# The projection weights of an attention block move from the sync queue to ScalarE's queue

## What was changed

The three weight loads leave the list of the sync engine, so that the load of the second chunk stands right behind the first. ScalarE issues them at the head of its program, behind a wait for the first half of the first chunk. Sizes, layouts and semaphores are those of before.

```diff
             for i in range(2):
                 rows = x[i * CH // 2:(i + 1) * CH // 2, :].rearrange("(t p) d -> p t d", p=P)
                 sp.dma_start(x_sb[:, 0, i, :].rearrange("p (b d) -> p b d", d=D), rows).then_inc((x_in[0], S["x_rest"])[i], 16)
-            sp.dma_start(wk_sb[:, :, :], wk.rearrange("(c p) n -> p c n", p=P)).then_inc(S["wk_in"], 16)
-            sp.dma_start(wq_sb[:, :, :], wq.rearrange("(c p) n -> p c n", p=P)).then_inc(S["wq_in"], 16)
-            sp.dma_start(wv_sb[:, :, :], wv.rearrange("(c p) n -> p c n", p=P)).then_inc(S["wv_in"], 16)
             load_x(1)
             load_turns(0)
             sp.dma_start(const_sb[:, :], consts).then_inc(S["const_in"], 16)
...
         @block.scalar
         def _(act):
+            act.wait_ge(x_in[0], 16)
+            act.dma_start(wk_sb[:, :, :], wk.rearrange("(c p) n -> p c n", p=P)).then_inc(S["wk_in"], 16)
+            act.dma_start(wq_sb[:, :, :], wq.rearrange("(c p) n -> p c n", p=P)).then_inc(S["wq_in"], 16)
+            act.dma_start(wv_sb[:, :, :], wv.rearrange("(c p) n -> p c n", p=P)).then_inc(S["wv_in"], 16)
+
             def full(job):
```

## The computation

```
xn  = layernorm(x)                                   # x: 2 x 2048 x 256, no scale or shift
q   = rope((xn @ wq).reshape(B, S, 16, 16))          # wq: 256 x 256
k   = rope((xn @ wk).reshape(B, S, 4, 16))           # wk: 256 x 64, shared by 4 heads each
v   =      (xn @ wv).reshape(B, S, 4, 16)            # wv: 256 x 64
a   = softmax(causal(q k^T / 4)) v                   # 16 heads
f   = real(ifft(fft(xn) @ (w_real + i w_imag))) + bias
out = x + a @ wo + f
```

## Where the time went without the edit

| | before |
|---|---|
| time, median of 3 runs | 151.55 us (151.44 to 152.8) |
| the profiled execution, span of the slowest core (core 0) | 149.0 us |
| spans of the other seven cores | 147.4 to 147.9 us |
| busy share: TensorE, VectorE, ScalarE, GpSimd | 95%, 74%, 68%, 43% |
| core 0, 16 to 18 us: granted TensorE clock | 0.50 of full |
| core 2, the same stretch | 1.00 |
| core 0, share of the 16 DMA engines, 2 to 4, 4 to 6, 6 to 8, 8 to 10 us | 0.88, 0.57, 0.87, 0.97 |
| issue to landing: wk, wq, wv | 3.7, 5.7, 5.7 us |
| issue to landing: half of the first chunk; a whole chunk (medians) | 3.0 us; 8.0 us |

### One profiled run, no edit

One profiled execution on the slowest core, in us unless ns is written; L12 is line 12 of the kernel. 1 busy time (PEld: TensorE's weight loads), 2 busy tenths in 40 slices (PEclk: granted clock), 3 DMA queues, 4 the chain that ended last, 5 costly groups with the idle time before them and its releaser, 6 DMA issues.

```text
span 149.0 us, 4912 instructions; the slowest of 8 cores (147.4 to 149.0 us)
## 1 busy us (share of the span) xinstructions
PE 141.1 (95%) x2052; PEld 99.1 (66%) x2052; DVE 110.2 (74%) x167; ACT 101.3 (68%) x203; POOL 63.7 (43%) x116
## 2 busy tenths in 40 slices
PE   5997998999999999999999999999999999999981
PEld 5953485776666676676676576666766777677750
DVE  2646979999989997999998999965999971120021
ACT  3025366732939877885786955997887898999900
POOL 7812150569996999447007500192047010470000
PEclk9999599999999999999999999999999999999999
DMA  4799999400000000000000001000100000010001
GB/s 138 172 255 295 292 276 319 117 4 2 2 5 2 4 4 2 4 0 4 0 7 0 4 0 36 5 7 0 37 4 0 4 4 2 4 37 4 4 0 35
DMA packets 7077, 7.81 MB, mean 52 GB/s; under 512 B 1040, under 2 KB 5776, under 8 KB 7056
## 3 DMA queue, kind: packets, MB, share of 16 engines
q1 hardware_dynamic: 7056, 7.51, 17.8%
HBM read 6.92 MB, written 0.52 MB: 50 GB/s over the span
## 4 chain that ended last, share of the span: by engine, by line
PE 81%; DVE 6%; DMA 5%; issue 2%; ACT 2%; SPq 2%; POOL 1%; DVEq 0%; POOLq 0%
PE psO L885 23%; PE ps L837 15%; PE ps L853 12%; PE ps L868 5%; DMA x_sb<-x_keys 5%; PE ps L939 3%; PE ps L762 3%; PE ps L930 3%; PE ps L747 2%; PE ps L767 2%; PE ps L900 2%; PE ps L840 1%; PE ps L808 1%; PE ps L919 1%; PE ps L909 1%
## 5 line engine op out<-in xcount | busy, mean ns | idle before, releaser
L663 DVE TENSOR_REDUCE pmax<-ps 128x2 f32<-128x1024 f32 (+1 forms) x64 | 71.0, 1154 | 4.0 <-PE ps L837 2.1
L837 PE MATMUL ps<-k_st,q_st 64*128 64x512 f32 (+3 forms) x160 | 34.9, 428 | 0.7 <-ACT q_st L516 0.6
L853 PE MATMUL ps<-q_st,k_st 64*128 64x512 f32 (+3 forms) x108 | 26.6, 398 | 0.0
L532 ACT ACTIVATE prob<-ps 128x512 f32<-128x512 f32 (+3 forms) x44 | 21.4, 535 | 5.4 <-PE ps L853 4.9
L837 PEld LDWEIGHTS ps<-k_st,q_st 64*128 64x128 f32 x160 | 16.3, 186 | 8.1 <-issue 3.1
L532 ACT ACTIVATE x_sb<-ps 128x512 f32<-128x512 f32 (+3 forms) x36 | 17.4, 548 | 2.3 <-PE ps L853 2.1
L885 PE MATMUL psO<-prob,v_sb 128*17 128x128 f32 (+3 forms) x576 | 18.4, 265 | 0.0
L853 PEld LDWEIGHTS ps<-q_st,k_st 64*128 64x128 f32 x108 | 14.3, 185 | 4.5 <-issue 1.4
L885 PEld LDWEIGHTS psO<-prob,v_sb 128*17 128x17 f32 x576 | 13.2, 97 | 5.7 <-issue 3.4
L448 POOL TENSOR_SCALAR x_sb<-x_sb 128x256 f32<-128x256 f32 x12 | 4.8, 402 | 25.4 <-ACT x_sb L532 19.9
L540 ACT ACTIVATE prob<-ps 128x1024 f32<-128x1024 f32 x14 | 14.2, 1036 | 1.9 <-PE ps L868 1.9
(11 more groups left out here) (94 smaller groups left out, 249.4 us busy)
## 6 DMA issues: line engine op xcount, KB each, us to landing
x_sb<-x_keys SPq DMA_DIRECT2D x3, 512.0 KB, 8.0
turns<-rope SPq DMA_DIRECT2D x4, 256.0 KB, 6.2
turns<-rope SPq DMA_DIRECT2D x8, 128.0 KB, 6.8
w<-w_freq SPq DMA_DIRECT2D x1, 516.0 KB, 7.9
x_sb<-x_keys SPq DMA_DIRECT2D x2, 256.0 KB, 3.0
dft_sb<-dft SPq DMA_DIRECT2D x1, 512.0 KB, 8.1
xo<-x_own SPq DMA_DIRECT2D x1, 512.0 KB, 9.8
out_rows<-xo SPq DMA_DIRECT2D x4, 128.0 KB, 1.7
```

Source lines behind the costliest of these rows:

```text
L532: nc.scalar.activation(prob_slot(g)[:, h, 0:w], bank[:, 0:w], ACT.Exp).then_inc(S["s_free"], 1)
L663: nc.vector.reduce_max(flat[:, :, at], two[:, :, 0:w], AX.X).then_inc(S["a_free"], 1)
L837: last = mm(two[:, h, at:at + w], q_st[half(h), p, b * CT + t, :, :].rearrange("j r q -> j (r q)"), k_st[half(h), p, first:first + w], sta ...
L853: mm(bank[:, 0:R * w], k_st[half(h), p, t * P:(t + 1) * P], q_st[half(h), p, b * CT + s0 // QT:(b + 1) * CT, :, :].rearrange("j t r q -> j ...
```

## Expected

TensorE is nine tenths busy over most of the span, so only idle time before about 24 us can be won: 1.5 us at best, about 0.2 where other cores set it, 0.8 taken; predicted 150.7 us, 149.5 to 152.0.

## Timing with the edit

New time over old: 1.028, so slower.

The change makes the kernel slower: 155.75 us (median; 154.96 to 157.94) against 151.50 us, a ratio of 1.028 with an interval of 1.022 to 1.034. The forecast was 150.7 us, 149.5 to 152.0. Ratios and medians of core spans in this document leave out executions in which part of the chip was slowed, while medians of times are over all executions, so that a ratio is not always the quotient of two medians; the profiled execution of the kernel with identity matmuls is one of those left out.

A forecast was written before the change was run, and what follows sets the result against it.

The forecast's parts named there:

- on a queue of their own, with no backlog ahead, I expect about 9.: Weights on ScalarE's queue, issued from about 3.6 to 5.1 us: expected to land at about 9 us, wanted at 9.56.
- a gain of 0.8 us: Whole kernel: 1.5 us at best, about 0.2 us where the cores other than core 0 set the end; 0.8 taken.
- The bound beside it: Weights landing as the wq load did, 5.7 us after issue: 9.8 to 10.3 us, just late for 9.56.
- a chance of one core: Core 0, the slowest: TensorE idles around 13 us, granted clock 0.50 from 16 to 18 us, span 149.0 us.
- The forecast's own way to a loss: Weights share transfer engines with two chunks, land near 10.5; first projection 1 us late on every core: 152.5 us.
- should pass through: Core 0: second chunk's load pulled ahead 1.5 us, passing to the rotation, where up to 2.1 us of VectorE's time are open.
- the three issues cost ScalarE nothing of note: ScalarE at the start: nothing else to do until 8.8 us, so issuing the three weights costs nothing.
- on core 2 the rotation hangs on the projection's operand: Core 2: operand comes at 13.95, rotation starts at 14.12, so an earlier chunk gives 0.2 us and no more.

The follow-up runs named there:

- third place: Against the kernel before: the three weights stay on the sync queue, but behind the second chunk and its rotary tables; 153.93 us, ratio 1.018 (1.008 to 1.028).

## Looking back

### Why the prediction was wrong

**The main cause.** The query weight, wq, lands too late. It was issued at 2.22 us and landed 4.2 to 5.7 us later; with the change it is issued at 3.95 to 4.62 and takes 8.5 to 11.0 us, so the first key projection, which waits for it, starts at 12.7 to 15.0 us in place of 9.5 to 10.6. TensorE stands idle for 2.0 to 5.8 us for it, its clock then falls on seven of eight cores, and the kernel takes 155.75 us in place of 151.50. Where the weights stayed on the sync queue but were asked for behind the second chunk and its tables, wq landed at 11.5 to 12.9 us and the kernel took 153.9 us (ratio 1.018, 1.008 to 1.028); where they stood directly behind the second chunk, wq landed at 10.3 to 11.4 and the ratio was 1.000. The change, with a landing at 12.6 to 14.9 and a ratio of 1.028, goes on in that order: the later wq, the longer the kernel. So by these figures the late place, and not the engine that issues, is the larger part. With every load but the first two chunks held back until the weights had landed, wq from ScalarE's queue took 4.1 to 5.4 us again. It is the other loads in flight that hold it.

**The step that failed: "on a queue of their own, with no backlog ahead, I expect about 9."** The forecast set a gain of 0.8 us against a price of nothing for the weights, because they would have a queue to themselves. An own queue is no way past the backlog. The landing was 12.6 to 14.9 us. While wq was on its way on one core (8.5 us), ScalarE's queue moved 0.39 MB and the sync queue 1.70 MB. From ScalarE's queue at nearly the same issue time wq took 4.1 to 5.4 us where everything behind the second chunk was held back, 7.2 to 8.6 with 0.6 MB of tables and constants in flight as well, and 8.5 to 11.0 with the third chunk and what follows too. And when the weights went from ScalarE's queue at 0.7 us, the second half of the first rows was the one to suffer: its statistics started at 5.9 to 7.7 us. The Trainium skill says in "DMA: Bandwidth & Descriptors", section "Issuing engines are not separate DMA queues", that loads of the scalar and the sync engine run on the same 16 DMA engines and interleave. The trace agrees: in the 8.5 us in which wq was on its way, packets of the sync queue took 80% of the 16 engines' time and those of ScalarE's 20%.

**The bound beside it failed too.** The forecast took 5.7 us, wq's landing in the kernel before, as the less good case, giving 9.8 to 10.3 us. That duration was read where the load was the fourth to be asked for, and DMA engines were busy only 0.57 of the time from 4 to 6 us. It did not hold with the change, where the share on that core from 4 to 14 us was 1.00. The forecast's own way to a loss, weights that share the transfer engines and land at 10.5 us, for 152.5 us in all, named the right mechanism, a late first projection; the landing in it was too early by 2 us and more, the time too short by 3.

**The clock was read as a chance of one core, not as a price of waiting.** The forecast saw core 0 at a granted clock of 0.50 and counted on winning that back. With the change 7 of 8 cores fall to 0.50 (1.2 GHz), 6 of them while TensorE waits for wq, and on the slowest core the three projections of the first chunk then take 5.5 us (14.40 to 19.9) where they took 3.2 at full clock (9.54 to 12.70). "TensorE: Matmul & The Clock Gate" in the Trainium skill, section "HAM oscillation — how this bites in real kernels", has waits for loads do this to a matmul loop; the trace agrees, with 4.2 us of waiting and 0.50 behind it on the slowest core. With the change and 12 identity matmuls more, which TensorE runs in the wait and whose result nothing reads, the median core span was 150.6 us, against 152.55 with the change and 148.7 for the kernel before. So of the 3.9 us that the median core loses, by my estimate about 2.0 are the clock and 1.9 the late start. The split is rough: the change was timed in another launch than the other two, and there the one profiled execution of the kernel before had a median core span of 147.65 us, which makes the loss larger. It is also of the median core; the time itself, that of the slowest core, did not fall clearly (155.2 us, ratio 1.002 to 1.039), as in most executions at least one core still fell.

**The gain was mis-sized.** The second chunk is issued 1.5 us earlier, as said, but of the 1.5 us that "should pass through", the median core gets 0.4: its statistics start at 9.43 in place of 9.79. The transfer engines are full, and the first tables, issued 1.5 us earlier too, move beside it; and on four cores VectorE now waits at most 0.15 us for the load, being busy with the first chunk until then. With the weights directly behind the second chunk on the sync queue, and ScalarE's queue unused, the ratio was 1.000 (0.997 to 1.004): the earlier rows and the later wq give nothing between them.

**What held.** That the three issues cost ScalarE nothing of note: they did push the load of its activation table, 1.28 us long, from 0.72 us to between 6.0 and 8.1, but it still ended before ScalarE's first copy began, at 9.0 to 10.6, and TensorE waited for wq long after that. And that on core 2 the rotation hangs on the projection's operand and not on the second chunk; it moved with the operand, from 14.12 to 18.19 us. But this was an argument against the change as well: what hangs on the projection suffers in full from a late wq.

**What stays open.** Why wq needs 8.5 us or more from ScalarE's queue in the change and 5.7 to 7.6 from the sync queue in the third place. With the third chunk held back it took 7.2 to 8.6, so part is what is issued later. Why so much of it gets past a load that has a queue to itself, 1.70 MB against 0.39, is not shown; how the transfer engines share their time between the two queues was not tried by itself. Nor was it shown that place and sharing add up to the whole 2.8%. And no run brought wq back from ScalarE's queue in time without a loss elsewhere: where the other loads were held, wq was early and the clock stayed up until 24 us, but GpSimd's late tables cost as much (155.1 us).

### What to carry to other kernels

Read the time to landing of a load together with what is in flight beside it; a load that is moved behind others takes on their company, and here a second issuing engine did not buy it a way past. Keep a small load that gates the first real work near the head of the queue: one chunk of rows ahead of it cost nothing here (ratio 1.000), the chunk and its tables cost 1.8%. A delay there can be paid twice where TensorE is left waiting, since its clock may fall as well. And holding other loads back to make way only moves the wait, here to GpSimd's list 20 us later.

### What the runs showed of the hardware

- Loads issued *after* one are moved ahead of its last bytes even on one queue. On the sync queue behind the second chunk, with the tables sent right behind, wq took 7.5 to 8.6 us, and by its landing on core 4 the queue had moved 2.15 MB, though only 1.38 MB had been asked for up to and with wq. From ScalarE's queue with the same chunk ahead and the tables held, though issued 1.2 to 2.0 us later, it took 4.1 to 5.4.
- Two queues do not get equal parts. While wq was on its way from ScalarE's queue (8.5 us on core 0), the sync queue moved 1.70 MB and ScalarE's 0.39 MB.
- The issue itself was longer where more had been asked for. wv's issue on ScalarE took 0.49 to 0.50 us where the tables were held or where it came at the very start, and 0.81 to 1.92 us with the change. On the sync queue in third place wk's took 2.67 us on core 4.
- A fall of the clock near the start goes through to the end: at nearly equal starts of the projection (13.25 to 13.91 us) cores at full clock spanned 150.5 to 151.2 us, and cores that had fallen to 0.50, one of them in the same execution, spanned 152.2 to 153.5.
